# Issuing all eight groups of the first adjacency chunk before GpSimd's wait for the row maximum, in a two-layer graph network on eight cores

**Profile.** The page is one execution under the profiler, slowest core; times in us unless marked ns, Lnnn a source line. Parts: engine busy times, 40 slices in busy tenths (PEclk is TensorE's granted clock), DMA queues, the critical chain, the costliest instruction groups (busy, mean ns, idle before and its releaser), DMA issues.

```text
span 408.8 us, 8652 instructions; the slowest of 8 cores (398.2 to 408.8 us)
## 1 busy us (share of the span) xinstructions
PE 369.2 (90%) x3644; PEld 335.6 (82%) x3644; DVE 305.4 (75%) x521; ACT 285.8 (70%) x376; POOL 69.0 (17%) x84
## 2 busy tenths in 40 slices
PE   3998994999999999999999799999988799988981
PEld 3897994999999999999999799999544578766740
DVE  3957762677899776899576799875746999899815
ACT  1597751676777895778885588892543799998941
POOL 1309311122212122112020700002300000050000
PEclk9999998899999999999999999999999999999996
DMA  6997999999999999999999999321999100000000
GB/s 158 156 77 39 85 133 80 77 77 79 73 83 76 99 84 123 99 76 88 100 77 122 104 76 81 27 67 37 263 264 217 27 2 3 0 2 2 2 0 26
DMA packets 60326, 33.34 MB, mean 82 GB/s; under 512 B 4448, under 2 KB 59776, under 8 KB 60288
## 3 DMA queue, kind: packets, MB, share of 16 engines
q0 software_dynamic: 37952, 20.98, 65.2%
q1 hardware_dynamic: 22336, 11.83, 12.2%
HBM read 76.29 MB, written 2.38 MB: 192 GB/s over the span
## 4 chain that ended last, share of the span: by engine, by line
PE 57%; DVE 15%; DMA 10%; ACT 7%; issue 5%; another core or an unknown queue 2%; POOL 1%; SPq 1%; DVEq 0%
PE banks L1042 40%; DMA mask<-in_adj_t 8%; PE banks L1160 5%; DVE w L776 5%; ACT mask L562 2%; PE banks L1075 2%; PE banks L967 2%; DMA xs<-in_x 2%; ACT rel L517 2%; PE banks L1023 1%; DVE mask L868 1%; PE banks L957 1%; DVE full L862 1%; POOL mask L364 1%
## 5 line engine op out<-in xcount | busy, mean ns | idle before, releaser
L1042 PE MATMUL banks<-hx,w 128*128 128x129 f32 x2048 | 234.5, 277 | 10.6 <-DVE w L776 10.4
L1042 PEld LDWEIGHTS banks<-hx,w 128*128 128x128 f32 x2048 | 231.9, 193 | 12.2 <-DVE w L776 11.1
L776 DVE SCALAR_TENSOR_TENSOR w<-rel,scal,mask 128x1024 f32<-128x1024 f32 x127 | 163.3, 1297 | 52.8 <-PE banks L1042 26.6
L517 ACT ACTIVATE rel<-rrow,scal 128x1024 f32<-128x1024 f32 x96 | 117.3, 1236 | 35.5 <-DVE w L776 35.0
L364 POOL DMA_DIRECT2D mask<-in_adj_t x64 | 47.9, 772 | 149.5 <-DMA mask<-in_adj_t 123.8
L562 ACT ACTIVATE mask<-mask,kb 128x512 int16<-128x512 bf16 x84 | 53.8, 708 | 3.4 <-DVE mask L878 3.3
L1160 PEld LDWEIGHTS banks<-mask 128*128 128x128 bf16 x768 | 45.1, 97 | 12.8 <-issue 6.3
L1160 PE MATMUL banks<-mask 128*128 128x129 f16 x768 | 50.3, 220 | 5.3 <-ACT mask L562 4.3
L517 ACT ACTIVATE rel<-banks,scal 128x1024 f32<-128x1024 f32 x31 | 37.2, 1204 | 23.0 <-DVE w L776 22.9
L878 DVE TENSOR_TENSOR mask<-m,est 128x2048 bf16<-128x2048 bf16 x24 | 30.3, 1262 | 0.0
L388 POOL TENSOR_TENSOR mask<-mask,off 128x1024 fp8e4<-128x1024 fp8e4 x4 | 10.1, 2531 | 59.4 <-DVE w L776 46.3
(11 more groups left out here) (206 smaller groups left out, 271.4 us busy)
## 6 DMA issues: line engine op xcount, KB each, us to landing
mask<-in_adj_t POOLq DMA_DIRECT2D x64, 256.0 KB, 50.0
m<-mask POOLq DMA_DIRECT2D x4, 1024.0 KB, 10.0
xs<-in_x SPq DMA_DIRECT2D x8, 256.0 KB, 6.4
xg<-in_x SPq DMA_DIRECT2D x4, 512.0 KB, 14.8
mask<-h_d SPq DMA_DIRECT2D x4, 512.0 KB, 7.4
rrow<-r_d SPq DMA_DIRECT2D x3, 512.0 KB, 10.5
h_d<-h SPq DMA_DIRECT2D x3, 512.0 KB, 15.1
h_d<-rel SPq DMA_DIRECT2D x1, 512.0 KB, 5.5
```

Of the source, the lines that this page charges most:

```text
L517: act.activation(rel[:, k % 2, :], rrow[:, c % 2, :] if c else wide, ACT.Relu, bias=nes[:, j:j + 1], scale=es2[:, j:j + 1]).then_inc(rel_d ...
L776: v.scalar_tensor_tensor(w[:, k % SLW, :], rel[:, k % 2, :], es[:, j:j + 1], mask[:, j, c * TB:(c + 1) * TB], ALU.add, ALU.mult).then_inc( ...
L1042: last = pe.matmul(acc[c % 2][it // PER][:, at:at + F1], w[:, k % SLW, it * P:(it + 1) * P], hx[:, j, 0:F1], start=j == 0 and it % PER == ...
```

**Old kernel.**

| | before |
|---|---|
| median of the device time | 406.24 us (403.6 to 407.03, 3 runs) |
| span of the profiled execution, slowest core | 408.8 us (cores 398.2 to 408.8) |
| TensorE matmul busy | 369.2 us, 90% |
| VectorE busy | 305.4 us, 75% |
| ScalarE busy | 285.8 us, 70% |
| GpSimd busy | 69.0 us, 17% |
| GpSimd's DMA queue | 37952 packets, 20.98 MB, 65.2% of 16 engines' span |
| chain that ended last | PE 57%, DVE 15%, DMA 10% (mask from in_adj_t 8%) |
| longest waits of VectorE's line 776 | 52.8 us in total |

**Computes.**

```python
# layer 0 (x: 4096 x 128, adj: 4096 x 4096, 0/1)
h = relu(layernorm(x));  h = h @ W.T
scores = (h * attn_src).sum(-1)[None, :] + (h * attn_dst).sum(-1)[:, None]
s = where(scores > 0, scores, 0.2 * scores) * mask      # mask = adj > 0
s = s - max(s, axis=1);  e = exp(s) * mask
x = x + elu((e / (sum(e, axis=1) + 1e-8)) @ h)
# layer 1: h = relu(layernorm(x)); node support adj_norm @ h through a GRU cell,
# three graph attention heads over adj through a second GRU cell, and
# x = x + diag * edge_output + diag * node_output, of which a core writes its own 512 rows
```

**Change tried.** GpSimd issued groups 0 and 1 of the first chunk (four DMAs) before it waited for the row maximum, and groups 2 to 7 behind the reduction over partitions. Now it issues groups 0 to 7 (16 DMAs) before that wait. The order of the loads in the queue, their layout, sizes and packets, and all waits are the same.

```diff
             pool.wait_ge(x_in[NG - 1], 16)
-            for n in range(2):
+            for n in range(G1):
                 load_mask(n)
             pool.wait_ge(rowmax, 1)
             pool.partition_all_reduce(amax[:, 1:2], amax[:, 0:1], P,
                                       bass.bass_isa.ReduceOp.max).then_inc(allmax, 1)
-            for n in range(2, C1 * G1):
+            for n in range(G1, C1 * G1):
                 load_mask(n)
```

**Effect.** New time over old: 1.0117, so slower.

| | before | changed |
|---|---|---|
| median of the device time | 406.63 us (403.6 to 407.89, 4 runs) | 410.44 us (408.75 to 413.16, 4 runs) |
| ratio to before | | 1.0117, 95% interval 1.0061 to 1.0173 |
| spans of the eight cores, profiled execution | 398.2 to 408.8 us | 406.3 to 408.2 us |
| TensorE matmul busy, slowest core | 369.2 us, 90% | 370.2 us, 91% |

The change made the kernel slower by 1.2%. The profiled execution after took 409.98 us, with 408.2 us as the span of its slowest core. Its slowest core is no longer than that of before; what moved are the other cores, which were up to 10 us faster before and now are all alike.

A forecast was written before the change was run, and what follows sets the result against it. Adjacency loads, not TensorE, were taken to bind in the first chunk and near the end of layer 0; 5.2 us off 406.24 us gave 401.0 us, range 397.6 to 404.6 us.

The forecast's parts named there:

- the cost of the 12 further issues: GpSimd before the first reduction: twelve issues at about 0.8 us end near 27.3 us, so the reduction at 31.00 us isn't delayed.
- The way to the other side that was named: GpSimd's issues slow or stop for queue room, reduction some 5 us later, time 411 us; slower by over 1%: 0.04.
- A chance of 0.04: Chance given to the changed kernel being slower by over 1%.
- The stream of loads: Adjacency loads in layer 0: the stream's end decides when the layer ends; every later load moves ahead by 5.8 us or less.
- A gap of 5.8 us: Fifth adjacency load lands at 41.6 us; in an unbroken stream about 35.8 us, 3.5 us after the fourth.
- 5.2 us were expected of it: Gain on the whole time: wait before 69.78 us shrinks by about 5 us, late waits keep their length.

**Why the prediction was wrong.**

The prediction was 401.0 us, and the kernel took 410.44 us for 406.63 us before.

**What decided it.** The first reduction over partitions in this program waits for a setup on GpSimd that shows as 6.3 to 14.4 us of idle time and starts only when GpSimd has gone through what stands ahead of it. With four loads ahead it began at 17.3 to 18.7 us. On four of the eight cores it was over when the row maximum came at 30 us, on two 0.7 and 0.9 us later, and on two 2.5 and 2.7 us later. With 16 loads ahead it began at 25.7 to 27.1 us, and the reduction started at 35.7 to 40.8 us, 37.9 us on average for 31.0 us before. Everything of the exponentials hangs on it. With the setup begun at 2.4 us in idle time, by a reduction of a constant, the same 16 loads ahead gave 404.19 us, a ratio of 0.9926 (0.9895 to 0.9956) to the kernel before, in place of 1.0117.

**The step that failed.** The prediction put the cost of the 12 further issues ahead of the reduction at nothing: they would end near 27.3 us, before the row maximum at about 30 us, so that the reduction at 31.00 us would not be held up. The issues did end at 26.4 us on the slowest core, and were not slower (16 in 12.09 us). But the end of the issues is not the time from which the reduction can start: the setup stands between them. The trace of the kernel before already had the hint. The two lines are the reduction on its cores 0 and 1 (start, length, and in brackets the idle time before it and what ended it):

```profile
30.20 0.40 POOL L377 PARTITION_ALL_REDUCE amax<-amax  x1 [12.78 <-DVE amax L686]
32.71 0.38 POOL L377 PARTITION_ALL_REDUCE amax<-amax  x1 [14.00 <-issue]
```

The first says that the row maximum was awaited. The second was released by nothing that the profile shows, 14.00 us after the last issue and 2.7 us behind the maximum: something else was under way in that wait. The prediction argued from the slowest core, where VectorE stands as the releaser, yet there too the reduction came 0.89 us behind the end of the maximum, where with the setup done early it comes 0.11 us behind. The Trainium skill, page "GPSIMD Engine Reference", section "2.1 Instruction dispatch", states that the first call to a freshly loaded kernel pays about 6 us with no visible instruction in the profile. With the reduction of a constant put first in the program, the traces show 6.6 to 7.0 us on the eight cores, a little more than that; beside running adjacency loads the wait was longer, up to 14.38 us.

**How the 6.9 us of delay divide.** With 15 memsets in place of the 12 issues, the reduction came at 35.1 us on average: 4.1 us of the delay come from standing later in program order alone. The other 2.9 us come with the loads: behind the memsets the setup showed 8.07 to 9.12 us, with only four loads out, which had landed by 30 to 33 us, and in the changed kernel 8.57 to 14.38 us. It does not take 16 loads for that. In the kernel before, with the setup begun behind four loads that were all still under way, it showed 13.35 to 14.00 us on the four cores where it ended behind the row maximum. What inside the setup the loads slow down was not measured.

**The way to the other side that was named had the right effect and the wrong cause.** It said that issues slow down or stop for room in the queue, that the reduction starts some 5 us later, and that the time is 411 us. The kernel took 410.44 us. But the issues did not slow down, and with the setup done early, 16 loads issued ahead left the reduction at 29.8 to 30.3 us. That 411 us came so close is in part luck: the reduction was 6.9 us late and not 5, and the earlier loads gave a part of it back. A chance of 0.04 was too small, as it was tied to one cause.

**The stream of loads moved ahead, with the reduction on time by less than forecast.** A gap of 5.8 us was to close. One row seems to bear it out: on core 5 of the kernel before, GpSimd's issue that waits for the fifth group of the first chunk came at 70.04 us, and with the setup done early and 16 loads ahead 5.5 us earlier. But the third row below is from the kernel with the setup done early and only four loads ahead, and there it came 4.7 us earlier as well:

```profile
70.04 1.48 POOL L364 DMA_DIRECT2D mask<-in_adj_t  x2 [11.70 <-DMA mask<-in_adj_t]
```

```profile
64.57 1.48 POOL L365 DMA_DIRECT2D mask<-in_adj_t  x2 [6.74 <-DMA mask<-in_adj_t]
```

```profile
65.33 1.48 POOL L365 DMA_DIRECT2D mask<-in_adj_t  x2 [7.70 <-DMA mask<-in_adj_t]
```

Taken over the issues of the 12 groups from that one on and over all eight cores, 16 loads ahead ran 5.1 us earlier than the kernel before, and 2.6 us earlier than with four loads ahead and the same early setup. The cores of these single executions scatter from 2.6 us later to 9.6 us earlier in the second comparison. In the changed kernel itself the stream ran 7.2 us earlier than before on average, with its other traffic put off too: the store of the factors on core 5 went out at 44.57 us for 36.36 us.

**And its worth was sized on one core.** 5.2 us were expected of it; with the reduction not held up it gave 3.1 us (407.29 us with the early setup and four loads ahead, 404.19 us with 16). The lead of 2.6 us is of that size. The cores differ as well: in the profiled execution of the kernel before, VectorE's waits for adjacency loads sum to 22.0 us on core 5 and to 7.3 us on core 2, which had less to give back. Nor were they all gone with the early setup and 16 loads ahead: five of the eight cores still waited, 2.4 to 19.3 us in sum. How much of the missing 2.1 us is due to each was not separated.

**Why only some cores became slower.** Over the eight cores of the two profiled executions, TensorE's adjacency stage, the products of line 1042, began 8.4 us later on average in the changed kernel and ended 2.1 us later: the earlier loads gave back 6.3 us. In the changed kernel this stage began 8.4 us later on core 2 and ended 7.7 us later, while on core 5 it began 8.5 us later and ended 3.0 us earlier. The products of line 1042 (duration min/median/max in ns, then first and last start in us) on core 2, before and after, and then on core 5, before and after:

```profile
L1042 PE MATMUL banks<-hx,w x2048: 272/275/378, 34.6 to 275.7; 128*128 128x129 f32 x187
```

```profile
L1042 PE MATMUL banks<-hx,w x2048: 272/275/378, 43.0 to 283.4; 128*128 128x129 f32 x187
```

```profile
L1042 PE MATMUL banks<-hx,w x2048: 272/275/583, 35.5 to 286.3; 128*128 128x129 f32 x187
```

```profile
L1042 PE MATMUL banks<-hx,w x2048: 272/275/422, 44.0 to 283.3; 128*128 128x129 f32 x187
```

So the earlier loads paid for core 5's delay and not for core 2's, which had little waiting to give back. (Core 5's span is shorter by 0.9 us only. Behind these products it took 2.1 us more, and its granted clock from 300 to 330 us was 0.89 for 1.00.) That is why the profiled spans went from 398.2 to 408.8 us to 406.3 to 408.2 us, with hardly a change at the top. Over the runs, the mean of the eight spans rose from 401.8 us (18 runs of the kernel before, taken with the experiments) to 406.6 us (4 runs of the changed kernel), and the mean of the slowest from 405.5 to 408.8 us.

**TensorE's start costs a little more than the wait.** On core 5 the reduction moved by 6.5 us (31.00 to 37.48 us) and the first product by 8.5 us. TensorE had stood idle from 30.4 to 39.0 us, the granted clock fell to 0.50 (1.2 GHz of 2.4 GHz), and the 16 products that spread the factors took 421 ns each in the median for 275 ns. From the first of them to the first product with the adjacency 5.0 us passed, for 3.0 us before.

**What to carry to other kernels.**

Before GpSimd's program is reordered, look at its first instruction of a new kind behind the place. A wait whose releaser is "issue" (nothing that the profile shows) on any core, or one that ends a good part of a microsecond behind the end of its releaser, as on the slowest core here, says that something unseen is being prepared there. The short MODIFY_POOL_CONFIG that the trace has ahead of it on the same line shows where that begins. Here it moved with what was put ahead of it. Let it happen early, in idle time: one reduction of a constant at 2.4 us turned this change from 1.2% slower to 0.7% faster. And size a gain on the cores that set the time after the change, not only on the one with the longest wait, and over many rows rather than one.

**What the runs showed of the hardware.**

The setup ahead of the first reduction over partitions showed as 6.3 to 7.0 us at the start of the program beside the first loads of x (eight cores each of the two kernels with the early reduction). Right behind four adjacency loads it showed as 13.4 to 14.0 us on the four cores where it can be seen, as 8.1 to 9.1 us where those four were ending, as 8.3 to 11.6 us behind ten loads and as 8.6 to 14.4 us behind 16. In the kernel before, MODIFY_POOL_CONFIG stands ahead of lines 371, 377 and 388, and not each is followed by such a wait. The one at 2.0 us is followed by its instruction at 2.15 us, and the one at 213.5 us (line 388) by the next row of core 5, 13.10 us later, which nothing waited for:

```profile
226.51 4.72 POOL L388 TENSOR_TENSOR mask<-mask,off 128x1024 fp8e4<-128x1024 fp8e4 x2 [13.10 <-issue]
```

A second reduction needs no setup: it started 0.11 us behind the row maximum (29.90 us, for a maximum that began at 29.58 us and took 0.21 us). GpSimd's own issues did not slow down with more loads outstanding: 16 took 12.09 us ahead of the reduction, and 12.08 us behind it.
